# Sorted records of three floats in chunks of three, and the third attention logit taken inside the tile's step

**Profile.** One profiled execution on the slowest core, in us unless ns is written; L12 is line 12 of the kernel. 1 busy time (PEld: TensorE's weight loads), 2 busy tenths in 40 slices (PEclk: granted clock), 3 DMA queues, 4 the chain that ended last, 5 costly groups with the idle time before them and its releaser, 6 DMA issues.

```text
span 1964.7 us, 30380 instructions
## 1 busy us (share of the span) xinstructions
PE 1562.6 (80%) x9093; PEld 1324.2 (67%) x9093; DVE 1226.3 (62%) x3149; ACT 915.7 (47%) x2641; POOL 1394.2 (71%) x1350
## 2 busy tenths in 40 slices
PE   3688999599988561688888888888898888888881
PEld 3466766588877551477777777777676777767770
DVE  8899999879977731344554545554454545445456
ACT  1588888578766560133343333433333333334333
POOL 4337777787887876777777777777777777777730
PEclk9899999789989776799999999999999999999995
DMA  2222221111211002433333333333333333333313
GB/s 89 81 63 73 68 68 49 39 36 46 62 37 51 16 6 65 143 102 104 102 100 103 102 103 104 102 102 103 100 102 101 102 103 102 102 101 102 100 51 131
DMA packets 102212, 162.99 MB, mean 83 GB/s; under 512 B 32190, under 2 KB 72762, under 8 KB 102040
## 3 DMA queue, kind: packets, MB, share of 16 engines
q0 software_dynamic: 55232, 113.59, 20.4%
q1 hardware_dynamic: 46808, 47.29, 7.5%
HBM read 139.76 MB, written 21.04 MB: 82 GB/s over the span
## 4 chain that ended last, share of the span: by engine, by line
POOL 32%; issue 13%; DMA 9%; DVE 2%; SPq 2%; PE 2%; ACT 1%; DVEq 0%; POOLq 0%; ACTq 0%
POOL arena L665 32%; DMA arena<-xn_rows,arena 9%; PE bank L1524 2%; SPq L558 1%; ACT side L1515 1%; POOL sorted_records L648 1%; DVE arena L1245 0%; DVE arena L1247 0%; SPq L563 0%; SPq L561 0%; DVE base L1287 0%; DVE arena L1252 0%; DVE arena L1244 0%; DVE arena L1117 0%; DVE ybuf L1182 0%
## 5 line engine op out<-in xcount | busy, mean ns | idle before, releaser
L1524 PE MATMUL bank<-arena 128*128 128x128 f32 (+3 forms) x6304 | 1140.4, 338 | 147.2 <-DVE arena L1117 60.6
L1524 PEld LDWEIGHTS bank<-arena 128*128 128x128 f32 (+1 forms) x6304 | 977.9, 188 | 287.5 <-issue 143.5
L665 POOL DMA_INDIRECT arena<-xn_rows,arena x852 | 848.8, 996 | 267.0 <-issue 246.3
L648 POOL DMA_INDIRECT sorted_records<-arena x448 | 521.9, 1165 | 217.2 <-issue 139.7
L1117 DVE TENSOR_TENSOR arena<-arena 128x640 f32<-128x640 bf16 x196 | 161.8, 826 | 30.2 <-DVE arena L1111 3.1
L1162 DVE CUSTOM_DVE_ANT_0 arena<-arena 128x256 f32<-128x256 f32 x98 | 38.0, 425 | 171.9 <-ACT arena L1448 171.9
L1111 DVE SCALAR_TENSOR_TENSOR arena<-io,arena 128x320 bf16<-128x320 f32 x196 | 95.9, 489 | 78.6 <-DVE wall L1204 39.7
L1167 DVE SCALAR_TENSOR_TENSOR att_prod<-sg,att_neg 128x9 f32<-128x9 f32 x49 | 8.4, 171 | 218.2 <-ACT sg L1456 218.2
L1524 PE MATMUL bank<-arena,base 128*128 128x128 f32 (+3 forms) x766 | 118.7, 287 | 25.1 <-ACT base L1303 16.9
L1524 PEld LDWEIGHTS bank<-arena,base 128*128 128x128 f32 (+2 forms) x766 | 111.0, 212 | 26.3 <-ACT base L1303 17.4
L1486 ACT ACTIVATE arena<-bank 128x256 f32<-128x256 f32 x49 | 18.8, 384 | 232.2 <-PE bank L1524 232.2
(11 more groups left out here) (312 smaller groups left out, 1910.3 us busy)
## 6 DMA issues: line engine op xcount, KB each, us to landing
arena<-xn_rows,arena POOLq DMA_INDIRECT x852
sorted_records<-arena POOLq DMA_INDIRECT x448
arena<-in_x SPq DMA_DIRECT2D x12, 512.0 KB, 4.1
xn_rows<-arena SPq DMA_DIRECT2D x12, 512.0 KB
x_plus_xn_rows<-arena SPq DMA_DIRECT2D x12, 512.0 KB
arena<-x_plus_xn_rows SPq DMA_DIRECT2D x12, 512.0 KB, 4.0
arena<-xn_rows SPq DMA_DIRECT2D x12, 512.0 KB
out<-base SPq DMA_DIRECT2D x4, 1024.0 KB
```

Of the source, the lines that this page charges most:

```text
L648: pool.indirect_dma_start(rec_dram, bass.IndirectOffsetOnAxis(ap=idx[0:PR, par, u:u + 1], axis=0), stage_rec[0:PR, par, u * 8:(u + 1) * 8] ...
L665: pool.indirect_dma_start(gring[:, c % GR, :], None, xn_dram, bass.IndirectOffsetOnAxis(ap=rring[:, c, 3:4].bitcast(I32), axis=0)).then_in ...
L1524: return pe.matmul(out_, lhsT, rhs, start=start, stop=stop, **kw)
```

**Starting point.**

- median of 3 runs: 1965.71 us (1962.69 to 1969.9)
- profiled execution, its own time: 1966.48 us
- its span: 1964.7 us
- mean granted TensorE clock: 0.928 of full speed
- scatters (L648): 448, from 64.1 to 772.3 us, 521.9 us busy
- gathers (L665): 852, from 779.5 to 1888.1 us, 848.8 us busy
- busy: TensorE, VectorE, ScalarE, GpSimd: 80%, 62%, 47%, 71% of the span

**Task.**

```python
def spmm(row, col, val, h):            # 6250 rows out
    return segment_sum(val[:, None] * h[col], row, num_segments=6250)

def gnn(x, w_low, w_high, ..., row, col):
    low  = relu(spmm(row, col, val_low,  x @ weight_low))
    high = relu(spmm(row, col, val_high, x @ weight_high))
    mlp  = relu(x @ weight_mlp)
    logits = concat([low @ att_low, high @ att_high, mlp @ att_mlp], axis=1)
    att = softmax(sigmoid(logits) @ att_vec / 3, axis=1)
    return 3 * (att[:, 0:1] * low + att[:, 1:2] * high + att[:, 2:3] * mlp)

def mix(x, ...):                       # linear attention over all rows, then an MLP
    q, k, v = split(x @ w_qkv + b_qkv); k, v = ln(k), ln(v)
    kv = einsum('bhnd,bhne->bhde', k, v) / HW
    return gelu((q @ kv + x) @ w1 + b1) @ w2 + b2 + x

xn = layernorm(x)
x = x + gnn(xn, ..., row=src, col=dst) + mix(xn)
x = x + ffn(layernorm(x))              # 256 -> 1024 -> 256 on the rows of the top half by a router
```

**Change tried.** Four things. A record has three floats: the source and the target node are packed as bits into one of them, and after the sort VectorE splits them again (`split_records`). A chunk has three records instead of two, so a batch needs 10 scatters instead of 16. The batches are 128 x 28 in two groups of 14 (before 128 x 30 in three of 10), so there are 30 of them, and padding to threes makes the columns 880 instead of 852. `SPILL` is 0, so all 13 mixes lie in batch slots. And the third logit, `mlp @ att_mlp`, taken before with two instructions a mix in the sorting stage, is one multiply-and-sum a tile in `stage` of the second stage.

```diff
-HG = 6
-BB = 30
-GS = 10
+HG = 7
+BB = 28
+GS = 14
+REC = 3
 GROUPS = BB // GS
-GC = 32
-OFF = 2016
+GC = 30
+OFF = 1800
...
-    UNITS = GC // 2
+    UNITS = GC // REC
     STEPS = PR * UNITS
-    CAP = 2 * STEPS
+    CAP = REC * STEPS
...
-    COLS = 4 * -(-(E + NB * G) // (4 * P))
+    COLS = 4 * -(-(E + (REC - 1) * NB * G) // (4 * P))
...
-    SPILL = 2
+    SPILL = 0
...
-    rec_dram = nc.dram_tensor("sorted_records", (CHUNKS, 8), F32).ap()
+    rec_dram = nc.dram_tensor("sorted_records", (CHUNKS, 3 * REC), F32).ap()
...
-                        stage_rec[0:PR, par, u * 8:(u + 1) * 8], None).then_inc(S(f"scattered{par}"), 16)
+                        stage_rec[0:PR, par, u * 3 * REC:(u + 1) * 3 * REC], None).then_inc(S(f"scattered{par}"), 16)
...
             def cell_records(g):
 
                 dve.wait_ge(S("cell_hot"), g + 1)
-                dve.wait_ge(S("from_pos"), g + 1)
                 for s in range(GROUPS):
                     t = slice(s * GS, (s + 1) * GS)
                     wait(dve, S("quot_used"), GROUPS * (g - 1) + s + 1)
-                    dve.tensor_tensor(cellrec[:, t, :].rearrange("p t (f c) -> p t f c", f=4),
-                                      cell[:, t, :].unsqueeze(2).to_broadcast([P, GS, 4, GC]),
-                                      raw[:, :, ds(g * BB + s * GS, GS)].rearrange("p f t -> p t f").unsqueeze(3).to_broadcast([P, GS, 4, GC]),
+                    dve.tensor_tensor(cellrec[:, t, :].rearrange("p t (f c) -> p t f c", f=3),
+                                      cell[:, t, :].unsqueeze(2).to_broadcast([P, GS, 3, GC]),
+                                      raw[:, :, ds(g * BB + s * GS, GS)].rearrange("p f t -> p t f").unsqueeze(3).to_broadcast([P, GS, 3, GC]),
                                       ALU.mult).then_inc(S("cellrec_ready"), 1)
...
             def mix_out(a, par):
...
                 ins.then_inc(S("mix_read"), 1)
-                dve.wait_ge(S("mix_read"), a + 1)
-                dve.wait_ge(S("mlp_ready"), 2 * a + len(pairs_of(a)))
-                dve.tensor_tensor(xl[:, par, 0:m, :], side[:, ds(FOUR * a * D, m * D)].rearrange("p (t d) -> p t d", d=D),
-                                  att_mlp[:, :].unsqueeze(1).to_broadcast([P, m, D]), ALU.mult).then_inc(S("l3_prod"), 1)
-                dve.wait_ge(S("l3_prod"), a + 1)
-                dve.tensor_reduce(l3[:, ds(FOUR * a, m)], xl[:, par, 0:m, :], AX.X, ALU.add).then_inc(S("l3_ready"), 1)
...
+            def split_records(k):
+
+                n = min(P, READ - k * P)
+                src = rring[:, k * P:k * P + n, 0:1]
+                both = rring[:, k * P:k * P + n, 3:4].bitcast(I32)
+                dve.wait_ge(S("rec_copied"), 2 * k + 1)
+                step(dve.tensor_scalar(src.bitcast(I32), both, SRC_AT, 2 ** ID_BITS - 1, ALU.logical_shift_right, ALU.bitwise_and), False)
+                dve.tensor_scalar(both, both, DST_AT, 2 ** ID_BITS - 1, ALU.logical_shift_right, ALU.bitwise_and).then_inc(S("rec_set"), 1)
+                dve.wait_ge(S("dve_step"), chain[0])
+                dve.tensor_copy(src, src.bitcast(I32)).then_inc(S("rec_set"), 1)
...
-                dve.tensor_copy(lg[:, 2:3], l3[:, ds(i, 1)])
+                    dve.wait_ge(S("mlp_ready"), 2 * NQ - 1)
+                dve.tensor_tensor_reduce(out=ybuf[:, :], in0=side[:, ds(i * D, D)], in1=att_mlp[:, :], scale=1.0,
+                                         scalar=0.0, op0=ALU.mult, op1=ALU.add, accum_out=lg[:, 2:3])
                 dve.wait_ge(S("lh_ready"), i + 1)
...
-                moved = bank[1][:, par * P:(par + 1) * P]
+                moved = bank[1][:, par * P:par * P + 3 * GC]
                 for j in range(GS):
                     ins = mm(moved, quots[s][:, j, :], cellrec[:, s * GS + j, :], s == 0 and j == 0, s == GROUPS - 1 and j == GS - 1,
                              skip_group_check=True)
-                    if s == 0 and j == 0:
-
-                        mm(moved[:, 3 * GC:4 * GC], ident[:, :], off[:, :], False, False, skip_group_check=True)
```

More of the change, by code:

```diff
@@ L36 @@
 EPS = 1e-5
+ID_BITS = 13
+DST_AT = 4
+SRC_AT = DST_AT + ID_BITS
+FLOAT_BIT = 1 << 30
+MAGIC = 1.5 * 2.0 ** 23
 SENTINEL = -3.0e38
@@ L88, in build @@
     MIX = NQ + 1
-    SPILL = 2
+    SPILL = 0
     OUT = ((0, 4), (4, 10), (10, 18), (18, 26), (26, 34), (34, 42), (42, 49))
-    assert D == 256 and HID == 1024 and T == 49 and NB < NT <= NR and G % 2 == 0 and G == 28
-    assert BB * P + NB <= PR * GC and T == FOUR * (NQ - 1) + 1 and G == 2 * MIX and BB * P + NB - OFF <= 2048 and OFF % GC == 0 and BB % HG == 0 and FULL < SLOTS
-    assert CHUNKS * 2 < 2 ** 17 and 2 * CBITS <= 24 and GR == 32 and BOTH == 10 and 8 * P >= COLS and READ * P // 2 <= CHUNKS and NBLK == 7 and COLS % 4 == 0 and (NB * BK) // (BK * H2) < H1
+    assert D == 256 and HID == 1024 and T == 49 and NB < NT <= NR and G % 2 == 0 and G == 30
+    assert BB * P + (REC - 1) * NB <= PR * GC and T == FOUR * (NQ - 1) + 1 and G >= 2 * MIX and BB * P + (REC - 1) * NB - OFF <= 2048 and OFF % GC == 0 and BB % HG == 0 and FULL < SLOTS
+    assert N <= 2 ** ID_BITS and NB * BK < 127 << 6 and SRC_AT + ID_BITS == 30
+    assert CHUNKS * REC < 2 ** 17 and 2 * CBITS <= 24 and GR == 32 and BOTH == 10 and 8 * P >= COLS and READ * P <= CHUNKS * REC and CHUNKS * REC % P == 0 and NBLK == 7 and COLS % 4 == 0 and (NB * BK) // (BK * H2) < H1
     xn_dram = nc.dram_tensor("xn_rows", (N, D), F32).ap()
     xx_dram = nc.dram_tensor("x_plus_xn_rows", (N, D), F32).ap()
-    rec_dram = nc.dram_tensor("sorted_records", (CHUNKS, 8), F32).ap()
+    rec_dram = nc.dram_tensor("sorted_records", (CHUNKS, 3 * REC), F32).ap()
     with ExitStack() as ctx:
@@ L142, in build @@
         side = sb("side", [P, T * D])
-        spare = T * D - GS * P
+        spare = T * D
         r1 = Region(0)
-        raw = r1.take([P, 4, SLOTS])
+        raw = r1.take([P, 3, SLOTS])
         bkt = r1.take([P, SLOTS], BF16)
+        steps = r1.take([P, STEPS], BF16)
         MIXED = r1.at
@@ L163, in build @@
         cell = r1.take([P, BB, GC], BF16)
-        cellrec = r1.take([P, BB, GC * 4])
-        steps = r1.take([P, STEPS], BF16)
+        cellrec = r1.take([P, BB, GC * 3])
         diag = r1.take([P, NB])
         rankf = r1.take([P, GROUPS * NB], F16)
-        stage_rec = r1.take([P, 2, GC * 4])
-        quots = [base[:, spare:T * D].rearrange("p (j q) -> p j q", q=P), side[:, spare:T * D].rearrange("p (j q) -> p j q", q=P),
-                 r1.take([P, GS, P])]
+        stage_rec = r1.take([P, 2, GC * 3])
+        quots = [r1.take([P, GS, P]) for _ in range(GROUPS)]
         iota_q = r1.take([P, STEPS], U16)
         many = r1.take([P, GROUPS, GS // 2, NB], BF16)
-        iota32 = r1.take([P, P])
+        row_iota = r1.take([P, P])
         earlier = r1.take([P, GS, GS], BF16)
@@ L181, in build @@
         posi = r1.take([P, BB], I32)
-        gci = r1.take([P, BB], I32)
-        p32 = r1.take([P, 2, BB])
+        thirtieth = r1.take([P, BB])
+        row_of = r1.take([P, 2, BB])
         dtmp = r1.take([P, UNITS])
@@ L205, in build @@
         w2f = r2.take([P, KF, D])
-        rec_rows = place_at(MIXED, [P, NBLK, 4 * P])
+        rec_rows = place_at(MIXED, [P, NBLK, 3 * P])
         assert NBLK * 4 * P <= 2 * KD * HID
@@ L267, in build @@
         hcnt = lead_take("base", [P, G, H2])
-        cnt_i = lead_take("base", [P, G], I32)
-        cnt_b = lead_take("base", [P, G], I32)
+        cnt_t = lead_take("base", [P, G])
+        cnt_c = lead_take("base", [P, G])
         runs = lead_take("base", [P, G])
@@ L283, in build @@
         ptab = lead_take("side", [1, NR], I32)
[L284 to L289, removed]
+        pcol = lead_take("side", [1, NB + 1])
+        starts = lead_take("side", [1, 2, NB])
+        span = lead_take("side", [1, NB])
+        over = lead_take("side", [1, NB])
+        over_sum = lead_take("side", [1, NB])
+        words = lead_take("side", [1, NB])
         far = r1.take([P, 2, NB])
@@ L295, in build @@
         halfdiff = lead_take("side", [P, P])
-        off_i = lead_take("side", [P, GC], I32)
+        dst_i = lead_take("side", [P, SLOTS], I32)
         wqkv = lead_take("side", [P, KD, 3 * D])
@@ L302, in build @@
         bkv3 = lead_take("side", [P, 2 * D], BF16)
-        row32 = lead_take("side", [P, P], I32)
+        row_no = lead_take("side", [P, P], I32)
         lead["base"] = 0
@@ L349, in build @@
         lg = sb("lg", [P, 3])
-        l3 = sb("l3", [P, T])
+        att_mlp = sb("att_mlp", [P, D])
         sg = sb("sg", [P, 8, 3])
@@ L512, in load_mix @@
             def load_mix(a, par):
-                wait(sp, S("l3_ready"), a - 1)
+                wait(sp, S("mix_read"), a - 1)
                 sp.sem_inc(S("sp_tick"), 1)
@@ L541, in _ @@
                 sp.wait_ge(S(f"scattered{par}"), SCAT * (G // 2))
-            rows = rec_dram.rearrange("(c h) f -> c (h f)", h=P // 2)
+            rows = rec_dram.rearrange("c f -> (c f)").rearrange("(r w) -> r w", w=3 * P)
```

(73 more changed lines are left out.)

32 lines of the change are left out of this document (12 added, 20 removed).

**Forecast.** Up to 780 us VectorE was to bind k-v slots and GpSimd's scatters mix slots, then the gathers. First gather 62 us earlier, 16 us given back, 1 us for splitting: -45 us, so 1920 us, range 1893 to 1944.

**Outcome.** Run time went up by 3.4%.

The changed kernel took 2033.07 us (median of 10 runs, 2023.6 to 2041.7) where the kernel before took 1965.66 us: the ratio is 1.0338, with a 95% interval of 1.0314 to 1.0362. It is 67 us slower, where 46 us less was forecast.

What follows compares the result with a forecast made beforehand.

Steps and rivals of the forecast that it cites:

- GpSimd's scatters bind the mix slots, and six of 16 go: Mix slots of the sorting stage: GpSimd's scatters set the limit, ScalarE waiting 4.6 us a slot; with six fewer, GpSimd no longer binds.
- A mix slot was 24.7 us: Sorting stage before the change: the length of each mix slot was taken as some 24.7 us.
- TensorE binds then: 22.16 us busy, less about 2 for narrower permutes, so 20.5: Mix slots after the change: TensorE sets the limit, its busy time less the permutes' saving giving 20.5 us a slot.
- The term for the permutes: TensorE in the mix slots: narrower permutes were to take about 2 us off its 22.16 us busy.
- VectorE is full in the k-v slots, so its 1.9 us less a slot shorten them, 25 us in all: K-v slots: VectorE, busy 24.24 of 25 us, gets smaller products and masks, saving 1.9 x 13, about 25 us.
- Three slots without a mix at 15 us: Sorting stage after the change: three slots without a mix take 15 us each, part of the 337 us replacing 375.
- Given back: 12 columns, 16 us: Gathers: padding to threes ends the last bucket's records about 12 columns later, 16 us lost; the other 16 columns cost nothing.
- The logit in the tile's step falls into time in which VectorE waits: Second stage: the moved logit, about 0.4 us a tile on VectorE, was to be hidden in its waiting time.
- The strongest way to no gain: ScalarE and TensorE hold slots, two batches cost 30 us, 28 columns 36, against 25 saved: about 2005 us; slower given 0.04.

**Why the prediction was wrong.**

**The main cause.** The change took 2033 us instead of 1966 because TensorE now stands 2.7 us in nearly every slot of the sorting stage and then, in most of them, runs up to 7 us at half clock. A slot is the time of one sorting batch: a k-v slot has the attention's k-v sums beside it, a mix slot the mix of four tiles. With two groups of one-hot rows instead of three, ScalarE makes the second group (6.0 us) while TensorE has only the first group and one transpose to do (3.9 us). The stop and the clock are 6.0 of a k-v slot's 25.2 us and 6.9 of a mix slot's 25.7 (with the stop filled by 4.91 us of idle products, so that TensorE never stood, the slots took 24.07 and 23.66 us, so 19.16 and 18.75 without the filling). Two runs show it: with ScalarE's rows for the second group made in the middle of the batch's own slot, and nothing else changed, the kernel took 1959.5 us; with ScalarE's order left alone and the stop filled with some 2.6 us of idle products (an estimate: twice as many took 5.08 us), it took 1958.8 us. The second leaves TensorE more to do and still saves 74 us, so most of the loss is not the stop but the clock behind it. The trace of the change has it too: two k-v slots in which the same stop was not followed by the half clock took 22.25 and 22.0 us, the eight others 25.7 in the mean. TensorE's clock is read in the rows: 28 matmuls took 3.32 us at a granted clock of 1.00 (2.4 GHz) ahead of the stop and 6.16 us at 0.50 to 0.55 (1.2 GHz) behind it. The Trainium skill, page "TensorE: Matmul & The Clock Gate", section "What's actually happening", says that "the default state is throttled, and activity releases the throttle"; the traces here agree, in both places in which a stop stood and was filled: 28 matmuls back from 6.16 to 3.36 us, and four of 512 columns back from 3.23 to 1.88 us.

**"GpSimd's scatters bind the mix slots, and six of 16 go"**: right for the slots from about 525 us on. Scatters fell from 448 to 300, GpSimd was 181 us less busy, and ScalarE's wait of 4.6 us a slot for them ended. But in the kernel before, the three mix slots from 445 to 505 us took 19.9 to 20.0 us each, and nobody waited there for scatters (VectorE was busy for 57.6 of the 60 us), so fewer of them had nothing to give back there. With the second group's rows made in the batch's own slot, mix slots took 20.7 us.

**"A mix slot was 24.7 us"**: mis-read. It fits a slow stretch, from 525 to 650 us; the mean over ten slots was 23.2 (19.9 to 26.7), so there was less to gain in them.

**"TensorE binds then: 22.16 us busy, less about 2 for narrower permutes, so 20.5"**: this is the step that failed. Measured were 25.7 us: 18.75 of work, 2.73 of stop and 4.2 put down to the clock. The 20.5 took TensorE to be free to run as soon as GpSimd was out of the way, and never laid ScalarE's rows for one group against TensorE's work on one, though the diff takes out the second of the permutes that hid them. It also took the clock as given, though the 22.16 us already held some of it: in the kernel before, TensorE stood 2.9 us a slot there for ScalarE, the window's granted clock was 0.86, and soon behind one such stop 12 matmuls of 256 columns took 4.36 us where four took 1.03:

```profile
593.49 0.27 PE L1524 MATMUL bank<-arena,ones_b 65*128 65x256 bf16 x1 [2.52 <-ACT arena L1361]
...
594.64 4.36 PE L1524 MATMUL bank<-arena 128*128 128x256 f32 x12
598.84 0.28 PE L1524 MATMUL bank<-arena,ones_b 65*128 65x256 bf16 x1
598.96 1.03 PE L1524 MATMUL bank<-arena 128*128 128x256 f32 x4
```

The term for the permutes was mis-sized too: 28 matmul instructions with 90 columns took 3.32 us, 119 ns each, and 20 with 128 columns 2.40 us, 120 ns each. At full clock the permute of a k-v slot's batch took 7.1 us before and 6.25 us with 90 columns, so 0.8 us less and not 2: a batch saves only the instructions that it has less (four, and two of 32 columns). The mix slot's own work is 18.75 us, less than the 20.5 of the forecast.

**"VectorE is full in the k-v slots, so its 1.9 us less a slot shorten them, 25 us in all"**: VectorE did fall, from 24.2 to about 19 to 21 us in 25, but the slots went from 24.2 to 25.2 us, as TensorE's path of work, stop and half clock was the longer one. Even with the second group's rows made early they stayed at 24.5, 2 us over the forecast, with a 3.6 us stop ahead of the k-v products. Those 2 us by 13 slots, 26 us, are most of the difference between the 1959.5 us of that run and the forecast 1920. That the slots would be shorter without this stop is not shown: filled with 6.95 us of products they took 25.7 us.

**"Three slots without a mix at 15 us"**: the last three took 18.1 to 18.6 us, with stops of some 3 us, and at a granted clock of 0.50 in the stretch from 755 to 768 us.

**"Given back: 12 columns, 16 us"**: right within 4 us. From the first gather to the end the change took 20.0 us more, and 15.4 us more with the second group's rows made early. The gathers' pace is the old one, (1965.5 - 824.4) / 879 = 1.30 us. Part of the 28 columns is gathered behind the last tile's need: from the last gather to the end it is 64.1 us instead of 76.6, which at that pace is 10 columns and not 16.

**"The logit in the tile's step falls into time in which VectorE waits"**: right. It is 419 ns and an 84 ns read a tile, and VectorE's wait ahead of the two other logits' multiply-and-sums, from 900 to 1800 us, fell from 127.0 to 116.7 us.

**"The strongest way to no gain"** named slots held at their old length by ScalarE and TensorE and 28 columns counted in full, 2005 us. The slots did worse than held, by the stop and the half clock, which that rival did not have.

**What to carry to other kernels.**

Where two engines hand groups of work to each other, write down for each group how long the one makes it and what the other does meanwhile: fewer, larger groups leave less work that hides the next group. Where a stop lands on TensorE, count it at its length plus what the half clock behind it may cost (here 2.7 us and in the mean another 3.3 to 4.2), and look at the granted clock of a few microseconds, since the means from 130 to 330 and from 450 to 700 us, 0.88 and 0.84, hide that it falls to 0.50. Matmuls with a new weight load each saved nothing by being narrower (119 ns with 90 columns, 120 ns with 128); whether the load sets that pace was not tried.

**What the runs showed of the hardware.**

More work made the kernel faster: 11 products a slot that nobody reads, some 2.6 us by estimate, took 74 us off. The clock fell behind stops of 2.45 us, 2.73 us and 3.6 us, at three places in the slot, though not each time: behind the same 2.73 us it stayed at 1.00 in two k-v slots of ten. In the mix slots with a stop of 1.73 us the window from 550 to 575 us shows 1.00.

A transpose in f32 is one matmul instruction of about 117 ns here, and an f32 product two. With transposes into other columns of the PSUM bank that held an open sum the kernel's output was wrong, and with products that are only added there it was right. The Trainium skill, page "PSUM — Partial Sum Buffer", section "The four PSUM rules", says that two accumulation groups open at once in one bank and quadrant cannot both start with the clearing flag. The two outcomes agree with it; the lost part of the sum itself was not read.
